# Four convolution chunks of the next image moved from the mix stretch to the plane stretch, in a two-layer convolution kernel

## The chip, the cores and the metric

The kernel runs on one core of a Trainium2 chip. That core has TensorE (PE, matmuls), VectorE (DVE), ScalarE (ACT), GpSimd (POOL) and SyncE (SP, which here only issues DMAs; ACT issues DMAs too). The metric is the device time of one execution in microseconds, lower is better. Of the kernel before, three runs gave 4189.39, 4195.71 and 4215.41 us; the median, 4195.71 us, is the time before.

## What is computed

Two layers in a row on `x` of shape (16, 64, 224, 224) in float32, each with a residual:

```python
x = x + conv3x3(group_norm(x), weight, bias)          # 64 -> 64 channels, masks on the weights
v = group_norm(x)
a = dw_vertical_31(dw_horizontal_31(v[:, :16]))       # 16 channels, one 31-tap filter each way
y = concat(a, v[:, 16:])
x = x + gelu(conv1x1(y))                              # 64 -> 64 channels
```

The group norm has 32 groups of two channels, over the whole picture, so the first layer needs statistics of all of `x` of an image before its first convolution, and the second layer needs statistics of all of the first layer's result.

## The kernel before, in words

An image lies on 128 partitions: 64 channels of its upper half (112 rows) and 64 of its lower half. It is worked in 28 **chunks** of 4 rows of each half (128 x 896 elements). The first layer's result of an image stays in SBUF in `x1`. The sixteen images run through a loop of two stretches, written in the same way on every engine (`images`, L154): `between(n)` and then `phase(n)`. The first 14 images (n = 0 to 13) are iterations of a hardware loop, images 14 and 15 are written out behind it.

- **`between(n)`, the stretch between the phases.** First the statistics of `x1` of image n are closed (L874 to L894: `bn_aggr`, group averages by small matmuls with `gavg`, a power on POOL, a Newton step, at the end the copy of `bc`). Then 16 **planes** (channels) go through the two 31-tap filters: a plane is read back from DRAM (`s_dram`, buffer `zt`, four deep, L317), normalised by ACT (`plane_norm`, L451), filtered by PE (`vertical`, L641 and L643), turned by an ACT copy (`plane_turn`, L457), filtered again (`horizontal`), given its bias by DVE (`plane_out`, L901) and written to DRAM (L461). Meanwhile DVE takes the first 12 of the 28 chunk statistics of image n + 2 (`chunk_stats`, L678; `SB = 12`), whose loads SP issues between those of the planes (L325). PE does one convolution chunk of the next image here, chunk 1 (L628).
- **`phase(n)`, the mix stretch**, 28 steps j. For image n: the 1x1 convolution (`mix_chunk`, L571) reads `x1`, ACT takes GELU from PSUM (`gelu`, L414 and L416), DVE adds the residual (`add`, L807), SP stores (L226). For image n + 1, at the same step j: PE convolves chunk j + 2 (`conv_chunk`, L549), DVE evacuates chunk j into the same rows of `x1` (`conv_out`, L815 and L818; it waits for `add(j)`) and takes its statistics (L826), ACT normalises chunk j + 3 in float16 and float32 (`norm`, L357 and L360) and DVE forms the float16 remainder (`rest`, L781). For image n + 2: DVE takes the statistics of chunk j + 12.

The order on each engine is the order of this code; there is no scheduler. What limits the run-ahead: `xt` holds 7 chunks of `x` (`XS = 7`), and a slot is loaded anew when its chunk has been evacuated (`load_x`, L214); the mix of images before the last has one pair of PSUM banks (L171), so `mix_chunk(j + 1)` waits for `gelu(j)`, and two result buffers `gt`, so `gelu(j + 2)` waits for the store of chunk j. The last image has two bank pairs and four buffers. Before a mix the split channels of its four rows have to come back from DRAM (`load_d`, L390, every fourth step), and `restore` (L399) puts the unfiltered channels back for the residual.

A statistics chunk k from 4 on may be loaded when chunk k - 4 has been counted (`stat_used`, L209). SP issues in order, so this wait holds whatever stands behind it:

```python
for c in range(SPLIT - 4):
    sp.wait_ge(va_done, n * SPLIT + c + 1)
    load_plane(c + 4)
    if stats and c + 4 < SB + 1:
        load_stats(sp, n + 2, c + 4, both)
```

## Time and profile before

| | us |
|---|---|
| median of three runs | 4195.71 (4189.39 to 4215.41) |
| the profiled execution, its own time | 4200.12 |
| its span, first to last instruction | 4197.9 |
| PE busy | 3417.4 (81%) |
| DVE busy | 3131.0 (75%) |
| ACT busy | 2186.4 (52%) |
| POOL busy | 17.8 (0%) |
| mean granted TensorE clock | 0.923 of full |

The profile's page gives shares over the whole span; a loop iteration consists of stretches with different limits, so the page alone doesn't tell what one stretch is worth. The time line of an engine, and the table of stretches, are read for one iteration, image 5, which begins with the closing of its statistics at 1551.5 us, and for images 14 and 15, which run without some of the work.

### The profile page before, as it was taken

The page shows a single profiled execution, that of the slowest core. Times are in us where ns is not written, and L with a number is a line of the kernel's source. Part 1 is how long each engine was busy: PE and PEld are TensorE (multiplying, and loading weights), DVE is VectorE, ACT ScalarE, POOL GpSimd, SP SyncE. Part 2 cuts the span into 40 slices and gives each one's busy share as a digit, 9 for nine tenths or more (in the row PEclk, how much of TensorE's full clock was granted, in tenths as well). Part 3 has the DMA queues.
Part 4 walks back from the last instruction along what each step waited for, and adds up shares of the span by engine and source line. Part 5 has one row for each costly group of instructions (what it writes and reads, how often), then busy time and mean ns, then how long its engine had stood idle before and what let it go on. Part 6 is the DMA issues. An engine that isn't in the chain of part 4 may idle for free.

```text
span 4197.9 us, 150687 instructions
## 1 busy us (share of the span) xinstructions
PE 3417.4 (81%) x60162; PEld 2528.2 (60%) x60162; DVE 3131.0 (75%) x4937; ACT 2186.4 (52%) x2845; POOL 17.8 (0%) x36
## 2 busy tenths in 40 slices
PE   1897969879797887969879698787978879699885
PEld 1665656656566565656656566565656656567572
DVE  6777959778595876959779596786959769587773
ACT  1335636455463655646456464555636556465555
POOL 0000000000000000000000000000000000000000
PEclk9999989999898999989989899998989989899996
DMA  8859889797897979879788897978879798796767
GB/s 211 214 133 231 216 201 244 206 226 211 209 237 192 246 188 232 227 195 248 199 226 215 201 244 202 230 205 217 234 185 252 187 228 226 194 249 175 187 167 213
DMA packets 414663, 892.52 MB, mean 213 GB/s; under 512 B 85317, under 2 KB 209349, under 8 KB 410309
## 3 DMA queue, kind: packets, MB, share of 16 engines
q1 hardware_dynamic: 252580, 574.98, 51.5%
q10 hardware_dynamic: 161312, 307.08, 30.4%
q8 instruction: 507, 8.31, 0.9%
q14 instruction: 264, 2.15, 0.2%
HBM read 569.77 MB, written 311.95 MB: 210 GB/s over the span
## 4 chain that ended last, share of the span: by engine, by line
issue 90%; DMA 3%; PE 2%; DVE 1%; ACTq 1%; ACT 1%; SPq 1%; POOL 0%; POOLq 0%; DVEq 0%
DMA x<-s_x_split 1%; PE ps L549 1%; DMA gt<-in_x 1%; ACTq L399 1%; PE ps L641 1%; PE ps L643 0%; PE ps L571 0%; ACT gt L416 0%; SPq L238 0%; DMA out_y<-xs 0%; DVE st L678 0%; DMA s_dw_out<-dwt 0%; DMA x<-s_dw_out 0%; DVE x L818 0%; POOL v L336 0%
## 5 line engine op out<-in xcount | busy, mean ns | idle before, releaser
L549 PE MATMUL ps<-zh,wt 64*64 64x448 f16 (+1 forms) x34560 | 1861.9, 342 | 128.0 <-DVE x L818 71.1
L549 PEld LDWEIGHTS ps<-zh,wt 64*64 64x64 f16 x34560 | 1241.7, 108 | 649.5 <-issue 356.2
L549 PE MATMUL ps<-zl,wt 64*64 64x448 f16 (+1 forms) x17280 | 1088.7, 340 | 3.7 <-issue 3.7
L807 DVE SCALAR_TENSOR_TENSOR gt<-gt,v,x 128x896 f32<-128x896 f32 x434 | 498.1, 1148 | 436.0 <-ACT gt L416 235.0
L571 PE MATMUL ps<-x,w1n 64*64 64x448 f32 x3584 | 489.8, 610 | 379.7 <-ACT gt L416 220.7
L549 PEld LDWEIGHTS ps<-zl,wt 64*64 64x64 f16 x17280 | 655.3, 108 | 170.8 <-issue 10.6
L414 ACT ACTIVATE gt<-ps,v 128x448 f32<-128x448 f32 x434 | 275.4, 635 | 872.2 <-issue 408.7
L818 DVE SCALAR_TENSOR_TENSOR x<-ps,v,xt 64x448 f32<-64x448 f32 x896 | 612.2, 683 | 13.3
L357 ACT ACTIVATE zh<-xt,v 128x896 f16<-128x896 f32 x448 | 509.3, 1137 | 214.2 <-PE ps L549 128.9
L416 ACT ACTIVATE gt<-ps,v 64x448 f32<-64x448 f32 x868 | 546.3, 629 | 11.1
L826 DVE BATCH_NORM_STATS2 st<-x 128x6 f32<-128x448 f32 x896 | 516.5, 618 | 15.5
L360 ACT ACTIVATE z<-xt,v 128x896 f32<-128x896 f32 x448 | 501.6, 1120 | 0.0
L781 DVE TENSOR_TENSOR zl<-z,zh 128x896 f16<-128x896 f32 x448 | 482.6, 1077 | 6.4 <-ACT z L360 6.4
L571 PEld LDWEIGHTS ps<-x,w1n 64*64 64x64 f32 x3584 | 143.3, 143 | 517.5 <-issue 494.8
L678 DVE BATCH_NORM_STATS2 st<-xs 128x6 f32<-128x448 f32 (+1 forms) x692 | 394.9, 615 | 76.5 <-DMA xs<-in_x 75.8
L901 DVE TENSOR_TENSOR dwt<-ps,dbias 112x448 f32<-112x448 f32 x256 | 159.2, 622 | 262.6 <-PE ps L643 159.5
L451 ACT ACTIVATE zt<-zt,bc 112x448 f32<-112x448 f32 x256 | 191.2, 759 | 280.1 <-DMA zt<-s_x_split 250.2
L641 PE MATMUL ps<-toe,zt 112*112 112x127 f32 x1024 | 232.0, 312 | 100.2 <-ACT pa L457 60.2
L815 DVE SCALAR_TENSOR_TENSOR x<-ps,v,xt 128x448 f32<-128x448 f32 x448 | 301.5, 673 | 11.3 <-PE ps L549 2.3
L641 PEld LDWEIGHTS ps<-toe,zt 112*112 112x112 f32 x1024 | 168.6, 203 | 119.5 <-ACT pa L457 78.0
L641 PE MATMUL ps<-toe,pa 112*112 112x127 f32 x1024 | 204.9, 282 | 30.1 <-DVE dwt L901 29.9
L643 PE MATMUL ps<-toe,zt 112*112 112x127 f32 x1024 | 219.1, 300 | 0.0
(95 smaller groups left out, 1397.9 us busy)
## 6 DMA issues: line engine op xcount, KB each, us to landing
out_y<-gt SPq DMA_DIRECT2D x868, 224.0 KB, 3.4
xs<-in_x SPq DMA_DIRECT2D x692, 224.0 KB, 5.0
xt<-in_x SPq DMA_DIRECT2D x454, 224.0 KB, 4.0
xt<-in_x ACTq DMA_DIRECT2D x442, 224.0 KB, 5.0
s_x_split<-x ACTq DMA_DIRECT2D x896, 56.0 KB, 3.7
zt<-s_x_split SPq DMA_DIRECT2D x256, 196.0 KB, 6.0
s_dw_out<-dwt ACTq DMA_DIRECT2D x256, 196.0 KB, 2.8
x<-s_dw_out ACTq DMA_DIRECT2D x224, 224.0 KB, 6.0
```

Source lines behind the costliest of these rows:

```text
L357: nc.scalar.activation(zh[:, ring(c), 1:W + 1], xt[:, c % XS], ACT.Identity, bias=col(NB1), scale=col(R1)).then_inc(zh_done, 1)
L360: nc.scalar.activation(z32[:, c % 2], xt[:, c % XS], ACT.Identity, bias=col(NB1), scale=col(R1)).then_inc(z32_done, 1)
L416: ins = nc.scalar.activation(flat(g[halves[h], 2:4]), ps[halves[1 - h], b + 1, 0:N], ACT.Gelu, bias=v[halves[h], BU:BU + 1], scale=1.0)
L549: ins = nc.tensor.matmul(ps[tile_of(h, g), conv_bank(c) + g, e * W:(e + nr) * W], wt[halves[h], hl, 3 * ky + kx, :], zz[halves[h], row:row ...
L571: ins = nc.tensor.matmul(ps[tile_of(h, g), mix_bank(n, j) + g, 0:N], w1n[halves[h], :], x1[halves[h], r:r + 2, :], start=True, stop=True)
L641: nc.tensor.matmul(o[:, m * H:m * H + BAND], planes[0][:, m * HH:(m + 1) * HH], band[:, PAD:TW], start=(m == 0), stop=False, skip_group_ch ...
L678: ins = dve_.bn_stats(st1[:, bass.ds(2 * k + r, 1), :].rearrange("p a s -> p (a s)"), chunk[:, 2 * r:2 * r + 2, :])
L781: dve_.tensor_tensor(zl[:, ring(c), 1:W + 1], z32[:, c % 2], zh[:, ring(c), 1:W + 1], ALU.subtract).then_inc(zl_done, 1)
L807: dve_.scalar_tensor_tensor(result(n, j), result(n, j), col(B0), x1[:, BL * j:BL * j + BL, :], ALU.add, ALU.add).then_inc(sum_done, 1)
L815: dve_.scalar_tensor_tensor(flat(x1[:, r:r + 2, :]), ps[:, b, 0:N], col(SOUT), flat(xt[:, j % XS, 0:2, :]), ALU.mult, ALU.add)
L818: ins = dve_.scalar_tensor_tensor(flat(x1[half, r + 2:r + 4, :]), ps[halves[1 - h], b + 1, 0:N], v[half, SOUT:SOUT + 1], flat(xt[half, j % ...
L826: ins = dve_.bn_stats(st2[:, 2 * j + r, :], x1[:, BL * j + 2 * r:BL * j + 2 * r + 2, :])
```

## The change

Four chunks (2 to 5) of the next image's convolution, and the evacuation of chunks 0 to 3, go from the mix stretch to the stretch between. What they need goes with them.

- PE: `conv_chunk` is cut into three parts by row of the kernel (`conv_part`, 36 matmuls each). In `between`, chunk 1 stands behind the group averages, with the matmuls for `bc` between its second and third part; chunks 2 to 5 stand in parts between `vertical(c + 2)` and `horizontal(c)` for c with c % 4 < 3. In the mix stretch PE starts its convolutions at step 4 with chunk 6.
- DVE: `early_out(0)` to `early_out(3)` evacuate those chunks in place, into the `xt` slot of the chunk, since `x1` still holds image n, and take their statistics there. The first two, with `rest` of chunks 3 and 4, stand ahead of the first four chunk statistics of image n + 2. In the mix stretch steps 0 to 3 have no evacuation and no `rest`.
- POOL: `tensor_copy` of the four chunks from `xt` to `x1` in the mix stretch, each after `add(c)`; a new semaphore `moved` releases the `xt` slot and `save`.
- ACT: `norm` of chunks 3 to 6 in `between`; `plane_turn` is an Identity activation instead of a copy. SP loads both halves of x chunks 7 to 10.
- `SB` goes from 12 to 16: sixteen chunk statistics of image n + 2 in `between` instead of twelve.

```diff
-    SB = 12
+    SB = 16
+    E = 4
...
+                if mix and conv:
+                    for c in range(E):
+                        at = pool.snap(moves, min_val=2, max_val=NI * CH + 2)
+                        pool.wait_ge(evac_done, (n + 1) * CH + c + 1 + EV0)
+                        pool.wait_ge(sum_done, at)
+                        pool.reg_add(moves, moves, 1 if c < E - 1 else CH - E + 1)
+                        nc.gpsimd.tensor_copy(x1[:, BL * c:BL * c + BL, :], xt[:, c]).then_inc(moved, 1)
...
             def between(n, conv, stats):
-                if conv:
-                    conv_chunk(n + 1, 1)
                 group(g2_step, G2_STEPS * n + 2, g2_mm, 2, mv[:, 1, 0:1])
                 group(g2_step, G2_STEPS * n + 5, g2_mm, 3, col(VE2))
+                if conv:
+                    for q in range(2):
+                        conv_part(n + 1, 1, q, [])
...
+                if conv:
+                    conv_part(n + 1, 1, 2, [])
...
                     if c + 2 < SPLIT:
                         vertical(c + 2)
+                    if conv and c % 4 < 3:
+                        conv_part(n + 1, 2 + c // 4, c % 4, [])
                     horizontal(c)
...
+                def early_out(c):
+                    conv_out(n + 1, c, xt[:, c])
+                    x1_stats(n + 1, c, xt[:, c])
+
+                if conv:
+                    early_out(0)
+                    rest(n + 1, 3)
+                    early_out(1)
+                    rest(n + 1, 4)
                 if stats:
                     for k in range(4):
                         chunk_stats(n + 2, k)
                 for c in range(SPLIT):
                     plane_out(c)
+                    if conv and c % 4 == 3 and 2 + c // 4 < E:
+                        early_out(2 + c // 4)
+                    if conv and c in (3, 7):
+                        rest(n + 1, 5 + c // 4)
                     if stats and c + 4 < SB:
                         chunk_stats(n + 2, c + 4)
...
+                if conv:
+                    load_x(act, n + 1, XS - 1, (1,))
+                    norm(n + 1, 3)
+                    norm(n + 1, 4)
                 act.wait_ge(g2_step, G2_STEPS * (n + 1))
...
-                nc.scalar.copy(flat(pa[:, c % 4]), ps[0:HH, 4 + c % 2, 0:N]).then_inc(pa_done, 1)
+                nc.scalar.activation(flat(pa[:, c % 4]), ps[0:HH, 4 + c % 2, 0:N], ACT.Identity).then_inc(pa_done, 1)
```

PE, in `between` of a loop iteration, from the third `vertical` on; `L641` and `L643` are the filter matmuls (`zt` vertical, `pa` horizontal). Before:

```order
L641 MATMUL ps<-toe,zt 112x127 [waits pa_done]
L643 MATMUL ps<-toe,zt 112x127
L641 MATMUL ps<-toe,zt 112x127
L643 MATMUL ps<-toe,zt 112x127
L641 MATMUL ps<-toe,pa 112x127 [waits dw_done,pa_done]
```

And now, where the filter lines are L683 and L685 and L582 is a convolution part:

```order
L683 MATMUL ps<-toe,zt 112x127 [waits pa_done]
L685 MATMUL ps<-toe,zt 112x127
L683 MATMUL ps<-toe,zt 112x127
L685 MATMUL ps<-toe,zt 112x127
L566 REGISTER_ALU [waits zh_done]
L529 REGISTER_ALU [waits evac_done,zl_done]
L582 MATMUL ps<-zh,wt 64x448 x24
L582 MATMUL ps<-zl,wt 64x448 x12
L683 MATMUL ps<-toe,pa 112x127 [waits dw_done,pa_done]
```

Between the two filters of a step stand 36 matmuls of another shape, at twelve of the sixteen steps.

DVE, in `between`, from the copy of `bc` that releases the planes on ACT. Before:

```order
L894 COPY bc<-ps 128x32
L673 ISA
L678 BN_STATS st<-xs 128x6 [waits s_in0]
L678 BN_STATS st<-xs 128x6
L678 BN_STATS st<-xs 128x6 [waits s_in1]
```

And now:

```order
L940 COPY bc<-ps 128x32
L836 ISA
L838 SCALAR_TENSOR_TENSOR xt<-ps,v,xt 128x448 [waits conv_done]
L841 SCALAR_TENSOR_TENSOR xt<-ps,v,xt 64x448 x2
L847 REGISTER_ALU
L849 BN_STATS st<-xt 128x6 [waits evac_done]
L849 BN_STATS st<-xt 128x6
L825 TENSOR_TENSOR zl<-z,zh 128x4x224 [waits z32_done,zh_done,conv_top]
L836 REGISTER_ALU
```

The same five rows (evacuation, statistics, remainder) follow once more for chunk 1, and only then the first chunk statistic of image n + 2, which before stood directly behind `bc`.

DVE, at the start of the mix stretch, from `add(1)` on. Before:

```order
L807 SCALAR_TENSOR_TENSOR gt<-gt,v,x 128x896 [waits r_in1,gelu_done]
L673 ISA
L678 BN_STATS st<-xs 128x6 [waits s_in0]
L678 BN_STATS st<-xs 128x6
L813 REGISTER_ALU [waits sum_done]
L815 SCALAR_TENSOR_TENSOR x<-ps,v,xt 128x448 [waits conv_done]
L818 SCALAR_TENSOR_TENSOR x<-ps,v,xt 64x448 x2
L824 REGISTER_ALU
L826 BN_STATS st<-x 128x6 [waits evac_done]
```

And now:

```order
L869 SCALAR_TENSOR_TENSOR gt<-gt,v,x 128x896 [waits r_in1,gelu_done]
L717 ISA
L722 BN_STATS st<-xs 128x6 [waits s_in0]
L722 BN_STATS st<-xs 128x6
L867 REGISTER_ALU
L869 SCALAR_TENSOR_TENSOR gt<-gt,v,x 128x896 [waits r_in2,gelu_done]
```

In steps 0 to 3 an `add` is followed by one chunk statistic and then by the next `add`.

## Rows read from the trace of the kernel before

**Rows 1.** The aggregates that open each image, by line L876: count and starts.

```profile
L876 DVE BATCH_NORM_AGGREGATE mv<-st x16: 1666/1672/1673, 280.3 to 4066.7; 128x2 f32<-128x336 f32 x16
```

**Rows 2.** Table of stretches: opening, planes, five adds; then images 14 and 15.

```profile
core 0: us, PE busy (x) PEld busy (x) DVE busy (x) ACT busy (x) POOL busy (x), PEclk, DMA share, GB/s
1551.50:1567.00 15.50, 8.40 (x118) 5.82 (x119) 6.85 (x26) 2.17 (x3) 0.55 (x1) 0.80 0.76 174
1567.00:1607.50 40.50, 32.82 (x256) 30.43 (x256) 20.03 (x35) 17.90 (x31) 0.00 (x0) 0.95 0.88 229
1622.90:1656.60 33.70, 30.14 (x560) 19.76 (x564) 30.66 (x45) 23.23 (x29) 0.00 (x0) 0.86 0.98 258
3854.20:3883.90 29.70, 29.70 (x256) 29.59 (x256) 9.37 (x15) 18.56 (x31) 0.00 (x0) 0.94 0.61 171
3898.00:3935.10 37.10, 33.62 (x612) 22.25 (x616) 26.97 (x37) 26.57 (x34) 0.00 (x0) 0.85 0.81 189
4119.60:4133.00 13.40, 10.10 (x48) 2.23 (x48) 4.52 (x5) 8.40 (x14) 0.00 (x0) 0.50 0.78 187
```

**Rows 3.** Time line of ACT: table load, then first three GELUs (start, length, idle before).

```profile
1564.82 1.28 ACT L451 ACT_TABLE_LOAD   x1 [21.71 <-DVE bc L894]
...
1620.83 0.63 ACT L414 ACTIVATE gt<-ps,v 128x448 f32<-128x448 f32 x1
...
1626.07 0.64 ACT L414 ACTIVATE gt<-ps,v 128x448 f32<-128x448 f32 x1 [1.14 <-issue]
...
1631.12 0.63 ACT L414 ACTIVATE gt<-ps,v 128x448 f32<-128x448 f32 x1 [0.95 <-issue]
```

**Rows 4.** Line L317, first four plane loads of image 5: issue and landing.

```profile
L317 SPq DMA_DIRECT2D zt<-s_x_split x4: 457/465/1174, 1557.7 to 1559.2; - x4
...
DMA to landing us min/median/max: 6.2/6.3/6.4
```

**Rows 5.** Time line of PE, prologue: convolution parts and wide matmuls in turn.

```profile
219.37 0.38 PE L586 MATMUL ps<-toe,ones 112*112 112x127 f32 x2
219.58 0.38 PE L588 MATMUL ps<-toe,ones 112*112 112x127 f32 x2
219.89 1.33 PE L549 MATMUL ps<-zh,wt 64*64 64x448 f16 x24
...
221.62 1.32 PE L549 MATMUL ps<-zh,wt 64*64 64x224 f16 x36
...
223.34 1.32 PE L549 MATMUL ps<-zh,wt 64*64 64x448 f16 x24
...
225.16 0.47 PE L586 MATMUL ps<-toe,ones 112*112 112x127 f32 x2
225.47 0.38 PE L588 MATMUL ps<-toe,ones 112*112 112x127 f32 x2
```

**Rows 6.** Time line of DVE: first two chunk statistics behind `bc`.

```profile
1564.62 2.19 DVE L678 BATCH_NORM_STATS2 st<-xs 128x6 f32<-128x448 f32 x4
```

**Rows 7.** Time line of SP: loads of chunk statistics 4 (two).

```profile
1569.97 1.21 SPq L212 DMA_DIRECT2D xs<-in_x  x2
```

**Rows 8.** Time line of DVE: adds 9, 13, 17 and 21 of image 5.

```profile
1683.46 1.15 DVE L807 SCALAR_TENSOR_TENSOR gt<-gt,v,x 128x896 f32<-128x896 f32 x1 [1.66 <-DMA x<-s_x_split]
...
1710.66 1.15 DVE L807 SCALAR_TENSOR_TENSOR gt<-gt,v,x 128x896 f32<-128x896 f32 x1 [1.97 <-DMA x<-s_x_split]
...
1737.35 1.15 DVE L807 SCALAR_TENSOR_TENSOR gt<-gt,v,x 128x896 f32<-128x896 f32 x1 [1.45 <-DMA x<-s_x_split]
...
1758.80 1.15 DVE L807 SCALAR_TENSOR_TENSOR gt<-gt,v,x 128x896 f32<-128x896 f32 x1
```

**Rows 9.** Time line of PE: a mix in the mix stretch's start.

```profile
1623.06 1.77 PE L571 MATMUL ps<-x,w1n 64*64 64x448 f32 x8 [4.56 <-ACT gt L416]
```

**Rows 10.** POOL's only recurring instruction, by line L336: min, median, max ns.

```profile
L336 POOL TENSOR_TENSOR v<-v x32: 549/550/555, 72.3 to 4070.9; 128x1 f32<-128x1 f32 x32
```

More of the change, by code:

```diff
@@ L214, in load_x @@
         def load_x(eng, m, c, hs):
-            eng.wait_ge(evac_done, m * CH + c + 1)
+            if XS <= c < XS + E and not (isinstance(m, int) and m == 0):
+                eng.wait_ge(moved, E * (m - 1) + c - XS + 1)
+            else:
+                eng.wait_ge(evac_done, m * CH + c + 1)
             for h in hs:
@@ L291, in phase @@
                         if j + 6 < CH:
-                            load_x(sp, m, j + 6, (0,))
+                            if not mix or j:
+                                load_x(sp, m, j + 6, both if mix and j <= E else (0,))
                         elif stats:
@@ L326, in between @@
                         load_stats(sp, n + 2, c + 4, both)
+                if stats:
+                    for k in range(SPLIT, SB + 1):
+                        load_stats(sp, n + 2, k, both)
             images(sp, phase, between)
@@ L379, in save @@
             def save(m, c):
-                act.wait_ge(evac_done, m * CH + c + 1 + EV0)
+                if c < E and not (isinstance(m, int) and m == 0):
+                    act.wait_ge(moved, E * (m - 1) + c + 1)
+                else:
+                    act.wait_ge(evac_done, m * CH + c + 1 + EV0)
                 for h in range(2):
@@ L424, in phase @@
                         if j + 3 < CH:
-                            norm(m, j + 3)
+                            if not mix or j + 3 >= XS:
+                                norm(m, j + 3)
                         elif stats:
@@ L431, in phase @@
                             norm_edge(m, 0)
-                    if conv and j:
+                    if conv and mix and 2 <= j < E + 2:
+                        save(m, j - 2)
+                    if conv and j > (E if mix else 0):
                         save(m, j - 1)
                     if conv and j + 6 < CH:
-                        load_x(act, m, j + 6, (1,))
+                        if not mix or j > E:
+                            load_x(act, m, j + 6, (1,))
                     elif conv and stats:
@@ L469, in between @@
                         plane_norm(c + 3)
+                    if conv and c in (2, 6):
+                        norm(n + 1, 5 + c // 4)
                     if c >= 3:
@@ new lines, in conv_part @@
+            def conv_part(m, c, q, late):
+                big = m * CH + c
+                if q == 0:
+                    at = turn(convs, NI * CH + EV0)
+                    pe.wait_ge(zh_done, big + 1)
+                    pe.wait_ge(zl_done, big + 1 + ZL0)
+                    if c in (0, CH - 1):
+                        pe.wait_ge(edge_zl[c == 0], m + 1)
+                    wait_turn(evac_done, at, convs)
+                if q == 2 and c < CH - 1:
+                    at = turn(tails, NI * CH + ZL0 + 2)
+                    pe.wait_ge(zh_done, big + 2)
+                    wait_turn(zl_done, at, tails, 2 if c == CH - 2 else 1)
+                ky = ((1, 0, 2) if c % 4 == 0 else (0, 1, 2))[q]
+                for t, (hl, zz, ee) in enumerate(((0, zh, eh), (1, zh, eh), (0, zl, el))):
+                    for kx in range(3):
+                        for h, g in TILES:
+                            for edge, row, nr, e in pieces(c, h, g, ky):
+                                if edge:
+                                    late.append((hl, ee, ky, kx, h, g, e))
+                                    continue
+                                ins = nc.tensor.matmul(
+                                    ps[tile_of(h, g), conv_bank(c) + g, e * W:(e + nr) * W],
+                                    wt[halves[h], hl, 3 * ky + kx, :], zz[halves[h], row:row + nr, kx:kx + W],
+                                    start=(q == 0 and t == 0 and kx == 0), stop=(q == 2 and t == 2 and kx == 2),
+                                    skip_group_check=True)
+                if ky == 0:
+                    ins.then_inc(conv_top, 1)
+                if q == 2:
+                    for hl, ee, ky, kx, h, g, e in late:
+                        ins = nc.tensor.matmul(ps[tile_of(h, g), conv_bank(c) + g, e * W:(e + 1) * W],
+                                               wt[halves[h], hl, 3 * ky + kx, :], ee[halves[h], kx:kx + W],
+                                               start=False, stop=True, skip_group_check=True)
+                    ins.then_inc(conv_done, 1)
@@ L562, in mix_chunk @@
+            def conv_chunk(m, c):
+                late = []
+                for q in range(3):
+                    conv_part(m, c, q, late)
             def mix_chunk(n, j):
@@ L609, in phase @@
                 for j in range(CH):
-                    if conv and j + 2 < CH:
+                    if conv and j + 2 < CH and not (mix and j < 4):
                         conv_chunk(m, j + 2)
```

83 lines of the change are left out of this document (29 added, 54 removed).

## Prediction

> **What bounds the kernel now.** First the starts of the aggregates: sixteen, from 280.3 to 4066.7 us; image 14's is one period before the last, and fourteen loop iterations take about 254 us each [rows 1]. So the change is worth fourteen times what it does to one iteration, plus image 14, plus nothing for image 15 and the prologue. Then the table of stretches, for image 5 [rows 2]. Opening, 15.5 us: all engines are mostly idle. Planes, 40.5 us: PE is busy for 32.8 of them and the DMA share is 0.88. Image 14 runs the same 16 planes without statistics loads in 29.7 us with PE busy all the time; that is PE's own need, and the other 10.8 us are waits for transfers. The first five adds of the mix stretch, 33.7 us: DVE is busy 30.7, the DMA share is 0.98, so two limits lie close together there. Last the time line of DVE in the rest of the mix stretch [rows 8]: four steps with statistics take 27.2 us (add 9 to add 13), four without 21.45 (add 17 to add 21). There DVE sets the pace, with a wait for a restored chunk every fourth step.
>
> So the change moves PE work into a stretch where PE has 7.7 us to spare, and takes DVE work out of one where DVE is the limit. The question is whether what comes out is more than what goes in.
>
> **Opening: -1.5 us.** The first plane is normalised behind a table load of 1.28 us that ACT can only start with `bc`, after 21.71 us of idleness [rows 3]. Now norm(3) stands ahead of the wait, takes the load on itself, and ACT does it while it would idle. `bc` itself comes earlier, since two parts of chunk 1 instead of three lie ahead of its matmul. But the first plane's load is issued at 1557.7 and lands after 6.2 to 6.4 us, at 1563.9 to 1564.1, with a further x chunk ahead of it on SP now [rows 4]. The first normalisation was at 1564.82 + 1.28 = 1566.1; with half a microsecond more for the load it is at about 1564.6. Bounds: 0 (the load lands later in a fuller queue) and -2.6.
>
> **Planes: +15.5 us.** Twelve parts of 36 matmuls come in. A part between two of its like takes 223.34 - 221.62 = 1.72 us [rows 5]; twelve take 20.6. Each stands between filter matmuls of another shape, and the prologue shows such a change both ways: from the last part to the first wide matmul 225.16 - 223.34 = 1.82, so 0.10 over a part; that first pair then takes 0.31 instead of 0.21 (225.47 - 225.16 against 219.58 - 219.37), 0.10 more; and back 0.31 again (219.89 - 219.58), 0.10 more [rows 5]. That is 0.30 a round trip, 3.6 for twelve. The Trainium skill, TensorEngine Tiling (Array Packing), section Key Properties, says the same of the kind: changing the tiling mode drains the engine. It gives no time; with the rule left out the stretch would cost 3.6 us less, and the rows agree with the rule.
>
> PE's own need was 29.7 us at a granted clock of 0.94 [rows 2], so up to 1.8 us of it is the price of the lower of its two levels, 1.2 instead of 2.4 GHz, after an idle start. Now the third part of chunk 1 ends shortly before the first vertical; I take 1.4 off.
>
> Then a wait that is easy to overlook. The loads of statistic 4 stand on SP between the plane loads and wait until statistic 0 has been counted. Before, DVE counted statistics 0 and 1 right behind `bc`, from 1564.62 on [rows 6], and SP issued the loads at 1569.97, when vertical(0) let it go [rows 7]. Now two evacuations with their statistics and remainders stand ahead. One such set is a DVE step without chunk statistics less its add: 21.45 / 4 - 1.15 = 4.2 us [rows 8], two are 8.4. With `bc` some 2 us earlier, statistic 0 is counted at about 1572, so SP's later plane loads start 2 us later than before while the first vertical is 1.5 us earlier. Plane 5's load lands some 6 us after that, and ACT, which takes things in order, has norm(5) behind it and the turn that horizontal(3) needs behind both. Bounds 0 and 5, taken 3. For the rest of the planes 3.4 to 3.7 us of PE work a step leave the transfers (0.88 busy at steps of 2.5) time enough; I add 0.5.
>
> Sum: 29.7 - 1.4 + 20.6 + 3.6 + 3.0 + 0.5 = 56.0 us against 40.5. Bounds 50.9 and 61. The 8 us DVE and ACT work of evacuations 2 and 3 and norms 5 and 6 is hidden by PE, which is longer at each step; without that cover it would cost at most those 8.
>
> From the last plane to the first add nothing is changed: the round trip through DRAM and the second table load remain, and neither PE nor DVE gets any of the moved work there.
>
> **Mix stretch, first five adds: -3.7 us.** Without the evacuations DVE is no longer the limit, but the pace is not free. GELUs follow each other at 5.24 and 5.05 us (1620.83, 1626.07, 1631.12) [rows 3], and this is a chain that has no convolution in it: mix at the low clock 1.77 [rows 9], issue of the restore about 0.95 and the GELU in three pieces of 0.63, with one bank pair, so that none overlaps the next. Five of them are 25.6 us, and at the fifth the restore lands behind the big loads of `load_d`, so that the add lags its GELU by some 4 us more: about 30.0 against 33.7. The transfers say no less: 258 GB/s over 33.7 us are 8.7 MB [rows 2]; without x chunk 6 (0.46 MB) and two saves (0.23 MB) 8.0 MB remain, 31 us at that rate. Bounds 0 and -6. That is the heart of it: a step without convolution costs almost what one with it cost.
>
> POOL's copies: before, POOL has only a 128 x 1 operation of 0.55 us [rows 10]; a DVE pass over 128 x 896 is 1.15 [rows 8]. I take 1.2 and a bound of 5. Chunk c's copy is wanted by an x load that norm(7) needs about 20 us after the first add, so even at the bound nothing waits. If it were not covered, SP would hold the stores behind it.
>
> **Rest of the mix stretch: -5.5 us.** Four steps lose their chunk statistic: 27.2 - 21.45 = 5.75 us [rows 8], of which PE may keep some: three parts of 1.72 and a mix at the higher clock, half of 1.77 [rows 9], are some 6.0 us a step, 24.2 for four, which would leave 3.0. DVE's extra work at the end of the stretch has given PE time so far; I take 5.5. Bounds -3.0 and -6.
>
> **Sum.** An iteration: -1.5 + 15.5 - 3.7 - 5.5 = +4.8, fourteen times +67. Image 14 has no statistics loads, so no SP wait and no saving of statistics: planes 53.0 against 29.7, +23.3; its first five adds took 37.1 us [rows 2], about 30 now, -7.1; opening -1: +15.2. Together +82 us on the profiled execution's 4200.1, which lies 0.1% above the median of the runs: **4282 us**, 2.1% slower.
>
> **Rivals.**
> - *Plane loads not late.* SP's wait costs nothing since the transfers catch up: -3.0 - 0.5 an iteration, 4282 - 49 = 4233. For it: the queue is idle just before. Against it: ACT's order. Chance 0.20.
> - *PE hides the shape changes too*: a further -3.6 in fifteen images, 4179. The prologue's rows speak against it. Chance 0.08.
> - *Faster.* The mix-only steps run as in the last image, where four adds take 13.4 us (4119.6 to 4133.0) [rows 2] instead of about 22: -8.6 in fifteen images, 4153. It decides if a step falls below 4.7 us, where the mix stretch gives back the planes' 4.8. Against it: that image has two bank pairs, four buffers and no x or statistics loads. Chance 0.06.
> - *Transfers bound the planes again.* Nine statistics loads cost 10.8 us before, 1.2 each; four more at that price add 4.8 an iteration: 4349. Against it: a step is a third longer now. Chance 0.10.
> - *Copies hold the adds.* A copy of 1.2 us in front of each of 60 adds gives 72 us more, 4354; but the next add comes some 5 us after the copy is released. The Trainium skill, SBUF — State Buffer, section Who interferes with whom, states such a mechanism: a DVE instruction with two SBUF inputs and a GpSimd instruction that reads SBUF lock each other out. No row of before has the two side by side. Chance 0.02.
>
> **How the numbers follow.** The forecast keeps 0.54; its own range, from the bounds taken half way, is +0.6 to +9 an iteration and +12 to +18 for image 14, 4220 to 4345. To hold 8 in 10 the range reaches down over 4233 to 4190 and leaves out the faster case, the lower rival and half of the upper ones. About 1% (42 us, so 4154 and 4238) is what a measurement of this kernel can tell from no change. Slower by over 1%: most of the forecast (0.48), the two upper rivals (0.12) and half of 4233 (0.10), 0.70. Faster by over 1%: 0.07. Within: 0.23.
>
> **What would show it.** In the table of stretches after: planes of 53 to 58 us with PE busy above 90% (right), or under 51 (shape changes hidden); a gap of PE of some 3 us near horizontal(3), released by ACT's turn; first five adds in about 30 us at a granted clock near 0.5; four steps from add 12 on at 21 to 24 us; a POOL copy near 1.2 us. Wrong if the GELUs of the first steps follow at 4 us or less, or if the planes show DMA waits throughout.

## The result, and the profile after

The changed kernel takes **4310.33 us** (median, 4302.77 to 4313.35) against 4196.84 us of the kernel before in the same comparison: ratio 1.0261, 95% interval 1.0225 to 1.0297. It is slower by 2.6%; the forecast was 4282 us.

The sixteen aggregates again divide the time. A loop iteration takes 261.57 us instead of 254.44, +7.13, which is +100 us for fourteen; image 14 takes 237.9 instead of 224.3. The table gives means over the fourteen iterations, from the starts in the time lines of both kernels (first vertical filter, last filter's end, adds 0, 5, 12 and 16, next aggregate), in us:

| stretch | before | after | measured | forecast |
|---|---|---|---|---|
| aggregate to first vertical | 15.33 | 14.55 | -0.8 | -1.5 |
| planes | 40.66 | 54.57 | +13.9 | +15.5 |
| gap, last filter to add 0 | 15.51 | 15.38 | -0.1 | 0 |
| add 0 to add 5 | 34.45 | 31.28 | -3.2 | -3.7 |
| add 5 to add 12 | 46.21 | 46.94 | +0.7 | |
| add 12 to add 16 | 27.52 | 23.72 | -3.8 | |
| add 16 to next aggregate | 74.76 | 75.14 | +0.4 | |
| rest of the mix stretch (last three rows) | | | -2.7 | -5.5 |
| iteration | 254.44 | 261.57 | +7.1 | +4.8 |

The same for one iteration, image 5 of the changed kernel, in the table of stretches (opening, planes, gap, first five adds, adds 12 to 16; columns as in [rows 2]):

```profile
core 0: us, PE busy (x) PEld busy (x) DVE busy (x) ACT busy (x) POOL busy (x), PEclk, DMA share, GB/s
1588.80:1603.10 14.30, 9.46 (x118) 5.82 (x118) 8.14 (x27) 6.48 (x7) 0.55 (x1) 0.69 0.95 221
1603.10:1657.10 54.00, 53.92 (x724) 42.84 (x724) 38.81 (x67) 22.24 (x35) 0.00 (x0) 0.97 0.80 209
1657.10:1672.50 15.40, 1.77 (x8) 0.34 (x8) 0.61 (x2) 3.17 (x4) 0.00 (x0) 0.56 0.71 123
1672.50:1703.90 31.40, 15.42 (x108) 5.20 (x112) 14.38 (x20) 14.58 (x21) 3.73 (x4) 0.51 0.88 223
1751.00:1774.70 23.70, 22.65 (x484) 18.35 (x479) 22.08 (x32) 16.20 (x20) 0.00 (x0) 1.00 0.79 211
```

In the planes (second row) PE is now busy for 53.92 of 54.00 us, where it was for 32.82 of 40.50, and the DMA share has fallen from 0.88 to 0.80 [rows 2]: PE is the limit there. In the first five adds (fourth row) PE is busy for 15.42 of 31.40 us and DVE for 14.38, both half of before: neither sets the pace any more, and yet the stretch is only 3 us shorter. In the gap (third row) PE works for 1.77 of 15.40 us.

PE's time line inside the planes, with a convolution part (L582) between filter matmuls (L683 and L685; start, length, what is worked on):

```profile
1610.73 0.38 PE L683 MATMUL ps<-toe,zt 112*112 112x127 f32 x2
1610.94 0.38 PE L685 MATMUL ps<-toe,zt 112*112 112x127 f32 x2
1611.25 1.33 PE L582 MATMUL ps<-zh,wt 64*64 64x448 f16 x24
1612.42 0.74 PE L582 MATMUL ps<-zl,wt 64*64 64x448 f16 x12
1613.09 0.47 PE L683 MATMUL ps<-toe,pa 112*112 112x127 f32 x2
1613.39 0.38 PE L685 MATMUL ps<-toe,pa 112*112 112x127 f32 x2
...
1614.70 0.38 PE L685 MATMUL ps<-toe,zt 112*112 112x127 f32 x2
1615.01 1.33 PE L582 MATMUL ps<-zh,wt 64*64 64x448 f16 x24
```

A part takes 1613.09 - 1611.25 = 1.84 us, 0.12 over the 1.72 among its like; the pair behind it 0.30 and the pair ahead of the next part 0.31 where 0.21 to 0.22 is usual (the first two lines). That is 0.30 to 0.31 us for a change of matmul shape there and back (a round trip), as [rows 5] had shown.

The chain in the mix-only steps: PE's mix, the three GELU starts on ACT, and two adds on DVE (in brackets the idle time before, and what ended it):

```profile
1677.81 1.77 PE L610 MATMUL ps<-x,w1n 64*64 64x448 f32 x8 [3.47 <-ACT gt L441]
...
1675.66 0.63 ACT L439 ACTIVATE gt<-ps,v 128x448 f32<-128x448 f32 x1 [3.33 <-issue]
1680.66 0.63 ACT L439 ACTIVATE gt<-ps,v 128x448 f32<-128x448 f32 x1 [3.08 <-issue]
1685.47 0.63 ACT L439 ACTIVATE gt<-ps,v 128x448 f32<-128x448 f32 x1 [2.89 <-PE ps L610]
...
1677.92 1.15 DVE L869 SCALAR_TENSOR_TENSOR gt<-gt,v,x 128x896 f32<-128x896 f32 x1 [4.29 <-DMA x<-s_x_split]
1683.43 1.15 DVE L869 SCALAR_TENSOR_TENSOR gt<-gt,v,x 128x896 f32<-128x896 f32 x1 [3.30 <-DMA x<-s_x_split]
```

Each mix waits for the GELU before it and runs at the low clock (granted clock 0.51 in this stretch); the GELUs follow at 5.00 and 4.81 us, and each add waits 3 to 4 us for its restored chunk.

### The profile page after: what moved, and what is told of

It is laid out like the page before. It is cut to its first block and busy times, and to the rows that moved or that the text cites. A ratio compares the mean times of both kernels' runs of the same rounds, so it can differ in the third digit from the quotient of the medians.

```text
span 4311.5 us, 150867 instructions
## 1 busy us (share of the span) xinstructions
PE 3485.3 (81%) x60162; PEld 2474.4 (57%) x60162; DVE 3134.4 (73%) x4937; ACT 2187.1 (51%) x2845; POOL 73.7 (2%) x96
## 5 line engine op out<-in xcount | busy, mean ns | idle before, releaser
L582 PE MATMUL ps<-zh,wt 64*64 64x448 f16 (+1 forms) x34560 | 1882.8, 345 | 50.0 <-DVE x L841 41.2
L582 PEld LDWEIGHTS ps<-zh,wt 64*64 64x64 f16 x34560 | 1219.4, 109 | 564.8 <-issue 254.1
L582 PE MATMUL ps<-zl,wt 64*64 64x448 f16 (+1 forms) x17280 | 1089.9, 341 | 4.0 <-issue 4.0
L610 PE MATMUL ps<-x,w1n 64*64 64x448 f32 x3584 | 543.5, 675 | 576.3 <-ACT gt L441 419.8
L582 PEld LDWEIGHTS ps<-zl,wt 64*64 64x64 f16 x17280 | 646.2, 108 | 184.1 <-issue 16.2
L379 ACT ACTIVATE zh<-xt,v 128x896 f16<-128x896 f32 x448 | 508.8, 1136 | 261.6 <-PE ps L582 175.5
L841 DVE SCALAR_TENSOR_TENSOR x<-ps,v,xt 64x448 f32<-64x448 f32 x776 | 530.3, 683 | 11.5
L382 ACT ACTIVATE z<-xt,v 128x896 f32<-128x896 f32 x448 | 501.5, 1119 | 0.0
L849 DVE BATCH_NORM_STATS2 st<-x 128x6 f32<-128x448 f32 x776 | 447.1, 618 | 13.4
L722 DVE BATCH_NORM_STATS2 st<-xs 128x6 f32<-128x448 f32 (+1 forms) x636 | 362.6, 614 | 60.7 <-DMA xs<-in_x 60.1
L838 DVE SCALAR_TENSOR_TENSOR x<-ps,v,xt 128x448 f32<-128x448 f32 x388 | 261.9, 675 | 15.9 <-PE ps L591 7.5
L683 PE MATMUL ps<-toe,zt 112*112 112x127 f32 x1024 | 213.2, 292 | 47.4 <-ACT zt L484 45.3
L683 PE MATMUL ps<-toe,pa 112*112 112x127 f32 x1024 | 210.7, 287 | 0.0
L685 PE MATMUL ps<-toe,zt 112*112 112x127 f32 x1024 | 210.1, 289 | 0.0
L490 ACT ACTIVATE pa<-ps 112x448 f32<-112x448 f32 x256 | 135.9, 531 | 121.6 <-PE ps L685 119.9
```

The source lines that it names most:

```text
L379: nc.scalar.activation(zh[:, ring(c), 1:W + 1], xt[:, c % XS], ACT.Identity, bias=col(NB1), scale=col(R1)).then_inc(zh_done, 1)
L382: nc.scalar.activation(z32[:, c % 2], xt[:, c % XS], ACT.Identity, bias=col(NB1), scale=col(R1)).then_inc(z32_done, 1)
L582: ins = nc.tensor.matmul(ps[tile_of(h, g), conv_bank(c) + g, e * W:(e + nr) * W], wt[halves[h], hl, 3 * ky + kx, :], zz[halves[h], row:row ...
L610: ins = nc.tensor.matmul(ps[tile_of(h, g), mix_bank(n, j) + g, 0:N], w1n[halves[h], :], x1[halves[h], r:r + 2, :], start=True, stop=True)
L683: nc.tensor.matmul(o[:, m * H:m * H + BAND], planes[0][:, m * HH:(m + 1) * HH], band[:, PAD:TW], start=(m == 0), stop=False, skip_group_ch ...
L722: ins = dve_.bn_stats(st1[:, bass.ds(2 * k + r, 1), :].rearrange("p a s -> p (a s)"), chunk[:, 2 * r:2 * r + 2, :])
```

## The experiments

Ratios are to the kernel before, with 95% intervals; the changed kernel stands at 1.0261. Stretches are means over the fourteen iterations, as above.

**Statistics alone, and convolution alone.** First the kernel before with `SB = 16`:

```diff
-    SB = 12
+    SB = 16
...
+                if stats:
+                    for k in range(SPLIT, SB + 1):
+                        load_stats(sp, n + 2, k, both)
```

> The statistics move alone: the kernel before with sixteen chunk statistics in the stretch between instead of twelve, no convolution chunk moved. The prediction's accounts: four more statistics loads cost the planes up to 1.2 us each there, 0 to +4.8 us an iteration, and the mix stretch saves 3.0 to 5.5, in sum -5.5 to +1.8, 4120 to 4222 us. Theory after the trace: the planes of the kernel before are limited by transfers, so they pay nearly the full 4.8, and the mix stretch saves 2.7 to 5.5: 4187 to 4226 us, the planes of image 5 near 45 us. Rival (transfers have room in the planes): planes at 40.5, 4120 to 4160 us, and then the statistics are the part of the change to keep.

Measured: 4205.47 us, 1.0007 (0.9992 to 1.0022). Then the changed kernel with `SB = 12`:

> The convolution move alone: twelve chunk statistics in the stretch between, as before, all the rest as changed. Theory (PE is the limit in the plane stretch): planes stay at 54 to 55 us, and the later steps of the mix stretch lose the 2.7 to 3.8 us that four steps without a statistic saved: 14 x 2.7 = 38 to 14 x 3.8 = 53 us more, 4348 to 4363 us. Rival (transfers limit the planes, sixteen statistics instead of twelve are part of the 54): planes at 49 to 50 us, and with the loss in the mix stretch 4280 to 4300 us.

Measured: 4364.8 us, 1.0395 (1.0365 to 1.0424), just over the 4348 to 4363 expected. The planes of image 5, first with the statistics alone, then with the convolution alone:

```profile
1571.70:1614.60 42.90, 36.27 (x256) 33.79 (x256) 24.25 (x43) 17.98 (x31) 0.00 (x0) 0.86 0.95 258
```

```profile
1619.60:1673.60 54.00, 53.96 (x724) 43.16 (x724) 34.42 (x58) 22.46 (x35) 0.00 (x0) 0.97 0.67 176
```

Statistics alone: planes 45.18 us in the mean (+4.5, four statistics at 1.1 each; image 5, shown, is a short one), adds 12 to 16 23.61 (-3.9), sum nothing. Here PE is idle for 6.6 of image 5's 42.9 us, ACT waits 19.5 us for plane loads, and the DMA share is 0.95: transfers limit, though this run moves the counting on DVE together with the loads and doesn't part the two. Convolution alone: planes 54.42, the same as with sixteen statistics, at a DMA share of 0.67; adds 12 to 16 go back to 27.30. So behind PE's 54 us the four statistics are free, and the whole loss in the planes is PE's. The rival "transfers bound the planes again" falls.

**Whole chunks instead of parts.** Four shape changes there and back instead of twelve.

```diff
-                    if conv and c % 4 < 3:
-                        conv_part(n + 1, 2 + c // 4, c % 4, [])
+                    if conv and c % 4 == 2:
+                        conv_chunk(n + 1, 2 + c // 4)
```

> Whole chunks instead of parts: chunks 2 to 5 each stand in one piece of 108 matmuls between two plane filters, so PE changes its matmul shape 4 times and back in the plane stretch instead of 12 times. Theory (PE is the limit in the plane stretch, and each change there and back costs the 0.31 us that the trace of the changed kernel shows): eight round trips fewer, 8 x 0.31 = 2.5 us an image, in fifteen images 37 us: 4310 - 37 = 4273 us, the plane stretch of image 5 at 51.5 us instead of 54.0. Rival (the changes are hidden in other waits, PE's busy time is only how the trace draws it): 4310 us, planes at 54. A further loss is possible where a whole chunk of 5.2 us holds up the turn of a plane: then PE shows a gap behind the chunk and the gain is smaller.

Measured: 4321.95 us, 1.0295 (1.0265 to 1.0325): nothing gained. Image 14, which has no statistics loads, has its planes 2.5 us shorter (52.4 to 49.9), the eight round trips to the tenth; the loop's planes are 55.20, +0.6. From the first vertical to the last filter PE is idle for 2.6 us in the mean over the iterations, in the changed kernel for 0.2. Image 5 shows why. PE in this kernel, around the third horizontal filter:

```profile
1615.66 0.38 PE L685 MATMUL ps<-toe,pa 112*112 112x127 f32 x2
1618.20 0.47 PE L683 MATMUL ps<-toe,zt 112*112 112x127 f32 x2 [2.16 <-ACT pa L490]
...
1619.25 0.63 PE L683 MATMUL ps<-toe,pa 112*112 112x127 f32 x2
```

ACT and SP at that place, in the same kernel:

```profile
1609.63 1.75 SPq L215 DMA_DIRECT2D xs<-in_x  x2
1611.48 0.52 SPq L327 DMA_DIRECT2D zt<-s_x_split  x1
...
1614.91 0.76 ACT L484 ACTIVATE zt<-zt,bc 112x448 f32<-112x448 f32 x1 [6.67 <-DMA zt<-s_x_split]
1615.58 1.12 ACT L379 ACTIVATE zh<-xt,v 128x896 f16<-128x896 f32 x1
1616.60 1.12 ACT L382 ACTIVATE z<-xt,v 128x896 f32<-128x896 f32 x1
1617.62 0.52 ACT L490 ACTIVATE pa<-ps 112x448 f32<-112x448 f32 x1
```

This is the prediction's chain step by step: SP waits for the count of a statistic until 1609.63, issues that statistic's two loads, and only at 1611.48 the plane load; ACT waits 6.67 us for it, then does norm(5) (L379 and L382), then the turn (L490) that PE waits for; filters behind the wait run 0.63 long instead of 0.38 until 1622.2. In the changed kernel the same loads were as late:

```profile
1609.01 1.97 SPq L215 DMA_DIRECT2D xs<-in_x  x2
1611.08 0.52 SPq L327 DMA_DIRECT2D zt<-s_x_split  x1
...
1614.46 0.76 ACT L484 ACTIVATE zt<-zt,bc 112x448 f32<-112x448 f32 x1 [6.55 <-DMA zt<-s_x_split]
```

but there PE had three parts and their shape changes to do, and never ran dry.

**Statistics ahead of the early evacuations**, first in the changed kernel, then with whole chunks:

```diff
-                if conv:
-                    early_out(0)
...
                 if stats:
                     for k in range(4):
                         chunk_stats(n + 2, k)
+                if conv:
+                    early_out(0)
...
```

> The four chunk statistics 0 to 3 stand ahead of the two early evacuations, their statistics and their remainders on DVE, as they stood directly behind the copy of bc before. Step of the prediction: SP waits for the count of statistic 0 and loads the later planes late, 3.0 us an iteration; then fourteen times 3 us come back, 4310 - 42 = 4268 us. Theory after the trace (PE never idles in the plane stretch, so nothing there is late): 4310 us within 0.3%.

Measured: 4297.96 us, 1.0231 (1.0202 to 1.0260), planes 54.66: no gain in the planes, as expected there.

> Whole chunks and, with them, the four statistics ahead of the early evacuations. With whole chunks alone image 14 (no statistics) came out 2.5 us shorter, eight round trips as forecast, but the loop's planes got 0.6 us longer: in image 5 PE waits 2.16 us for the turn of plane 3, which stands on ScalarE behind a plane load that landed at 1614.9, and runs at the lower clock for 3 us behind that wait. Theory: that load was late because SP held it behind the count of statistic 0 (to 1609.63 us), the step of the prediction that cost nothing in the changed kernel, where the convolution parts filled that time. Then this kernel gets the 2.5 us of the round trips back in every image: planes at 51 to 52.5 us, 4310 - 15 x 2.5 = 4273 us, at best 4255. Rival: the whole chunk of 5.2 us ahead of horizontal(2) makes the gap by itself, whatever SP does: 4305 to 4322 us, planes at 54 to 55.

Measured: 4276.17 us, 1.0171 (1.0146 to 1.0196), planes 52.92, a little over the 51 to 52.5 expected; in image 5 PE no longer waits for ACT's turn, and in the mean it is idle for 1.1 us instead of 2.6. The two edits that gained nothing alone give 0.9% together, 2.63 us an iteration, of which 1.65 lie in the planes: behind the twelve shape changes lay the wait that the prediction had counted beside them. The two terms are not a sum; the larger hides the other.

**Two of the four chunks in the gap.**

```diff
-                    if conv and c % 4 < 3:
+                    if conv and c < 8 and c % 4 < 3:
                         conv_part(n + 1, 2 + c // 4, c % 4, [])
                     horizontal(c)
+                if conv:
+                    for c in (4, 5):
+                        conv_chunk(n + 1, c)
```

> Chunks 2 and 3 in parts between the planes as in the changed kernel, chunks 4 and 5 whole behind the last horizontal filter, where PE waits for the planes' way through DRAM (9.3 us idle until the first mix in image 5 of the changed kernel). Theory (PE limits the planes of the changed kernel): six parts less bring PE's need to 29.7 + 1.7 + 6 x 2.03 = 43.6 us, so that transfers limit again, at the 45.2 us that sixteen statistics alone gave; two chunks are 10.6 us in a gap of 9.3, +1.3; an iteration 261.6 - 9.4 + 1.3 = 253.5 us, image 14 9 us shorter: 4310 - 122 = 4188 us, range 4165 to 4205. Rival (the gap is no free place, because the chunks there delay the first mix by their full 10.6 us): 261.6 - 9.4 + 10.6, 4327 us.

Measured: 4220.93 us, 1.0035 (1.0020 to 1.0050), above the 4165 to 4205 expected and far below the rival's 4327. Planes and gap of image 5:

```profile
1572.70:1620.50 47.80, 42.92 (x494) 36.62 (x498) 38.82 (x66) 22.07 (x35) 0.00 (x0) 0.96 0.89 233
1620.50:1636.50 16.00, 11.30 (x243) 7.49 (x242) 0.64 (x2) 3.17 (x4) 0.00 (x0) 0.98 0.72 129
```

Two chunks, some 10 us of PE work, make the gap 0.9 us longer in the mean (16.28 against 15.38); the planes lose 7.1. The place was the dear part of the change. The planes came out at 47.51, 2.3 over my estimate; PE is not full there (42.92 of 47.80): it waits 3.1 us for DVE's `plane_out` and 1.8 us for ACT's turn. What held those two is not settled.

**Statistics in the gap**, in the kernel before:

```diff
-                    if stats and c + 4 < SB + 1:
+                    if stats and c + 4 < 13:
                         load_stats(sp, n + 2, c + 4, both)
+                if stats:
+                    for k in range(13, SB + 1):
+                        load_stats(sp, n + 2, k, both)
```

(with `SB = 16`, and the counts of 13 to 15 behind the last `plane_out` in the same way)

> The kernel before with sixteen statistics, of which 13 to 15 are loaded behind the last plane load and counted behind the last plane, in the gap, instead of between the planes. The statistics alone gave 4.5 us longer planes and 3.9 us less in steps 12 to 16, no change in sum. Theory (they cost the planes because of the transfers ahead of plane loads): planes at 41 to 42 us, the gap 0 to 2 us longer, the mix stretch 3.9 us shorter: an iteration 0 to 3.5 us shorter, 4148 to 4197 us. Rival (four loads of 0.46 MB at 230 to 260 GB/s, 7 to 8 us, hold up the planes' own store and load in the gap): gap 20 us or more, 4205 to 4260 us.

Measured: 4190.15 us, 0.9967 (0.9947 to 0.9987). Planes 43.56, gap 15.61, adds 12 to 16 23.79. Better than between the planes, but three loads moved away won back 1.6 us of 4.5, not all.

**The restore ahead of the filtered rows.** In the changed kernel, every fourth step:

```diff
-                        if j % DG == 0 and j // DG + 2 < CH // DG:
-                            load_d(j // DG + 2)
                         if j + 1 < CH:
                             gelu(j + 1)
+                        if j % DG == 0 and j // DG + 2 < CH // DG:
+                            load_d(j // DG + 2)
```

> The changed kernel with one order changed on ScalarE: in every fourth step the load of the next sixteen filtered rows is issued behind the restore and the GELU of the next chunk instead of ahead of them. In the changed kernel the adds 5, 9, 13 and 17 come 9.71, 9.08, 7.64 and 7.17 us after the one before, the others 5.2 to 6.3 us. Theory (the restore lands late because it stands behind that load in the same queue): up to 10 us an iteration come back; some of it is lost again, since PE has used up its lead by add 25; 5 to 10 us an iteration, 4160 to 4235 us. Rival (the restore is late whatever the order, since all transfers share the engines at a share of 0.99 there): 4300 to 4310 us.

Measured: 4271.86 us, 1.0165 (1.0136 to 1.0193); an iteration 3.45 us shorter, under the 5 to 10 expected; the time lies between both ranges. Adds 1, 2 and 5 of image 5:

```profile
1658.01 1.15 DVE L869 SCALAR_TENSOR_TENSOR gt<-gt,v,x 128x896 f32<-128x896 f32 x1 [4.54 <-DMA x<-s_x_split]
1665.11 1.15 DVE L869 SCALAR_TENSOR_TENSOR gt<-gt,v,x 128x896 f32<-128x896 f32 x1 [4.89 <-DMA x<-s_x_split]
...
1682.34 1.13 DVE L869 SCALAR_TENSOR_TENSOR gt<-gt,v,x 128x896 f32<-128x896 f32 x1
```

Add 5 has lost its wait, and the step to it falls from 9.71 to 6.60 us; but add 2 now comes 7.43 us behind add 1 instead of 5.45, and the step from 5 to 6 takes 7.79 instead of 6.29. The load still delays a restore, now the next one: from issue to landing the restore of chunk 5 takes 6.5 us in the mean instead of 9.2, but that of chunk 2 takes 6.1 instead of 3.7.

**The filtered rows in halves**, in the kernel before:

```diff
-                        if j % DG == 0 and j // DG + 2 < CH // DG:
-                            load_d(j // DG + 2)
                         if j + 1 < CH:
                             gelu(j + 1)
+                        if j % 2 == 0 and j // DG + 2 < CH // DG:
+                            load_d(j // DG + 2, (j % DG // 2,))
```

> The kernel before, with the load of sixteen filtered rows in two halves, one for each half of the picture, at steps 4k and 4k + 2 and behind the GELU of the next chunk, instead of both ahead of it at step 4k. In the kernel before adds 5, 9, 13 and 17 come 8.74, 8.48, 8.65 and 8.08 us after the one before, where 6.29 and 5.36 are usual: 9.9 us an image. In the changed kernel, with the whole load behind the GELU, 3.4 us came back, since a part of the wait went to the add after. Theory (the add waits for a restore that stands behind up to 0.46 MB in its queue; half of it fits in the step's slack): 5 to 9.9 us in each of 16 images, 4200 less 80 to 158, 4042 to 4120 us. Rival (moved, not removed): 3.4 us an image, 4145 us or more.

Measured: 4127.07 us, 0.9856 (0.9810 to 0.9902). The time lies between the 4042 to 4120 expected and the rival's 4145. An iteration is 4.95 us shorter, just under the 5 to 9.9 expected. Adds 5, 9, 13 and 17 follow at 6.68, 6.38, 6.36 and 6.29 us instead of 8.74, 8.48, 8.65 and 8.08; that is 8.2 us less, of which the steps from add 1 to 2 (7.99 instead of 6.29), 10 to 11 (7.84 instead of 6.28) and 14 to 15 (6.89 instead of 6.28) take 3.9 back. The wait of every fourth step was about half removed and half moved. The edit also puts the load behind the GELU; what the halving gives by itself no run parts from that.

**A second pair of banks in the first steps.** In the changed kernel:

```diff
-            return 4 + 2 * (j % 2) if last(n) else 4
+            return 4 + 2 * (j % 2) if last(n) or j < 6 else 4
```

(the count for which `mix_chunk` waits is adapted)

> The changed kernel with a second pair of PSUM banks for the mixes of steps 0 to 5, so that a mix no longer waits for the GELU of the chunk before it. In the changed kernel the GELUs of the first steps follow at 5.24, 5.04, 4.82, 4.91 and 5.03 us, each 0.1 to 0.3 us behind the issue of its restore, which stands behind its mix, which waits for the GELU before. Theory: with the mix off that chain the next limit lies close behind: a result buffer comes free a store after its add (add 2 to 3 us behind the GELU's start, add 1.15, store 0.2 to issue, 4 to 5 to land), 8 to 9.5 us for two steps, 4.0 to 4.7 a step; a gain of 0.3 to 0.9 us in four steps of fifteen images, 4255 to 4295 us. Rival (the faster case of the prediction: steps run at the last image's pace of 3.35 us): four steps by 1.7, 4210 us. Rival (the restore, not the bank, sets the pace): 4300 to 4310 us.

Measured: 4262.05 us, 1.0159 (1.0123 to 1.0195). Steps 0 to 3 take 3.01, 4.14, 5.73 and 5.27 us instead of 5.56, 5.45, 5.37 and 5.18. The third to fifth GELU of image 5:

```profile
1661.36 0.63 ACT L439 ACTIVATE gt<-ps,v 128x448 f32<-128x448 f32 x1 [3.68 <-DMA out_y<-gt]
...
1666.24 0.63 ACT L439 ACTIVATE gt<-ps,v 128x448 f32<-128x448 f32 x1 [2.96 <-DMA out_y<-gt]
...
1670.63 0.63 ACT L439 ACTIVATE gt<-ps,v 128x448 f32<-128x448 f32 x1 [2.48 <-DMA out_y<-gt]
```

Now the store of the result buffer ends each wait: the two buffers are the next limit, at nearly the same pace (the GELUs follow at 5.33, 4.84 and 5.79 us in the mean). The bank bought 3.9 us in the first two steps, of which add 5 (10.67 us after add 4 instead of 9.71) takes 1.0 back; an iteration is 3.5 us shorter.

**All together, and the same without the convolution.**

> The convolution move with what the other runs found: chunks 2 and 3 whole between planes, chunks 4 and 5 whole in the gap behind the last plane, statistics 0 to 3 ahead of the early evacuations, statistics 13 to 15 loaded and counted behind the planes, two bank pairs in steps 0 to 5, the filtered rows loaded in halves behind the GELUs. Theory (each place takes work while its own limit is not reached, and the gains add up): from the iteration of 255.6 us with two chunks in the gap, planes 2 to 4 us less, the banks 3.5, the halves 3.4 to 5: 243 to 247 us, in sum 4040 to 4100 us. Rival (the gains are one gain: with less waiting in the first steps PE or VectorE is the limit over the whole mix stretch, and what one step gives the next takes): 4110 us or more.

Measured: 4119.09 us, 0.9783 (0.9750 to 0.9817).

> The kernel before without any convolution moved: sixteen statistics with 13 to 15 behind the planes, and the filtered rows loaded in halves behind the GELUs. The halves alone gave 4127 us, these statistics alone 0.8 us an iteration. Theory (the two meet in different stretches and add up): 4127 - 11 = 4116 us, 4100 to 4127. Rival (they meet in steps 12 to 16, where the one takes the waits in which the other's work lay): 4127 to 4140 us. Beside the run with everything together this shows what the move of the convolution itself is worth where its place is free.

Measured: 4162.36 us, 0.9912 (0.9878 to 0.9947). With everything together the rival held: the gains are not a sum. In the second run neither did: 4162 lies above the rival's 4127 to 4140 as well, and not for the rival's reason, since steps 12 to 16 kept their gain (22.36 us instead of 26.07). With everything together (image 5: planes, gap, first five adds)

```profile
1540.00:1586.00 46.00, 43.75 (x494) 39.31 (x498) 34.37 (x57) 22.89 (x35) 0.00 (x0) 0.90 0.90 242
1586.00:1602.90 16.90, 12.42 (x251) 7.78 (x250) 3.79 (x7) 3.25 (x5) 0.00 (x0) 1.00 0.61 115
1602.90:1631.50 28.60, 10.58 (x64) 2.84 (x68) 14.76 (x21) 14.62 (x21) 3.73 (x4) 0.51 0.92 244
```

the first five adds take 27.18 us in the mean, 7.3 less than before, but the planes stay at 46.29, +5.6. An iteration is 249.50 us, against 249.49 with the halves alone; the intervals of the two ratios touch. So what is moved here is not shown to gain anything over the halves alone. Against the same without the convolution it does, 0.9783 to 0.9912 with intervals apart; the better places, the second bank pair and the order of the statistics are in this difference together. And sixteen statistics, worth 0.8 us an iteration alone, cost 1.4 beside the halves (250.92). Why that is so is not settled: the planes pay 3.5 us, steps 12 to 16 return 3.7, and 1.3 are lost behind add 16.

## Why the forecast held, and where its steps were off

The side and the main mechanism were right: PE work that did not fit went into the planes at its own price, and a step without convolution costs almost what one with it cost. An iteration came out 2.3 us over the forecast, fourteen times 32 us, and image 14 1.6 under (+13.6 against +15.2). Part of the nearness is luck: the rest of the mix stretch was 2.8 us dearer than forecast, and the planes were 1.6 us cheaper.

**Planes, right with two errors that offset each other.** 29.7 + 12 x 1.72 + 12 x 0.31 = 54.1 us, and 54.0 was measured in image 5. I had taken 1.4 off for the low clock and put 3.5 on for late loads. In the loop the first did not come: in image 5 the verticals start at full rate and fall back within 2 us, and the planes' mean granted clock is 0.97, so (1 - 0.97) x 54 = 1.6 us are still paid. The verticals of image 5, then the planes of image 14, where it did come (granted clock 1.00, 52.4 us):

```profile
1603.11 0.47 PE L683 MATMUL ps<-toe,zt 112*112 112x127 f32 x2 [2.25 <-ACT zt L484]
1603.41 0.38 PE L685 MATMUL ps<-toe,zt 112*112 112x127 f32 x2
1603.63 0.38 PE L683 MATMUL ps<-toe,zt 112*112 112x127 f32 x2
...
1604.59 0.63 PE L683 MATMUL ps<-toe,zt 112*112 112x127 f32 x2
1605.01 0.63 PE L685 MATMUL ps<-toe,zt 112*112 112x127 f32 x2
```

```profile
3950.20:4002.60 52.40, 52.38 (x727) 41.52 (x724) 24.26 (x38) 22.04 (x35) 0.00 (x0) 1.00 0.38 102
```

In image 5 the pairs of matmuls (L683, L685) are 0.22 us apart at first, behind the change of shape (0.30), and 0.42 from 1604.59 to 1606.70. The second, SP's wait, was real but hidden: the loads were late as described, and PE had its parts to do meanwhile, so that the gap of some 3 us that I had named as a sign did not come. In its effect on the planes this is the rival with loads that are not late (chance 0.20), by another mechanism. The step that failed is the addition of the wait to PE's work; whole chunks, with less to hide it, brought the wait out. The shape change is shown by its absence: image 14 with eight round trips less is 2.5 us shorter, 0.31 each. By the Trainium skill, TensorEngine Tiling (Array Packing), section Key Properties, a change of tiling mode drains the engine; the trace agrees in that a change costs time, 0.31 us there and back for this pair of shapes, and doesn't show the draining itself. The bounds that I gave for the planes, 50.9 and 61, are not what my terms add up to: with the clock's 1.8 off and no late loads they give 52.1, with nothing off and a wait of 5 they give 59.4. What was measured lies inside both.

**Opening, -0.8 instead of -1.5.** `bc` came 3 us earlier, but plane 0 landed 13.63 us after the aggregate instead of 11.50 (means over the iterations): its load was issued 1.0 us later, behind the further x chunk, and was 1.1 us longer on the way, at a DMA share of 0.95 instead of 0.76 [rows 2] in image 5. I had allowed half a microsecond for this; the measured value lies midway between my forecast and the bound of 0 that I gave for it. My reading that all engines are mostly idle there was wrong for PE, which is busy for 8.40 of 15.50 us [rows 2]; nothing in the sum hung on it.

**First five adds, -3.2 instead of -3.7.** The GELUs at 5.24, 5.04, 4.82, 4.91 and 5.03 us are the chain as worked out, 25.0 us for five. That the bank is its first limit, and the result buffers a second one close behind, is shown by the second pair of banks.

**Rest of the mix, -2.7 instead of -5.5: the mis-sized term.** It lies just outside my bounds of -3.0 and -6. 5.75 us came from two foursomes of steps in [rows 8], of which one holds a wait for a restored chunk (add 13, 1.97 us idle) and the other, ending at add 21, holds none. Four steps alike differ by 4 x (6.29 - 5.36) = 3.7, and 3.8 and 3.9 were measured. Of this another 1.1 is lost at the step from add 24 to 25 (5.44 to 6.53 us in the mean, 5.36 to 8.92 by iteration). Image 3 of the changed kernel has one of the longer ones, 7.85 us; PE's mix of chunk 25, ACT's issue of its restore, and adds 24 and 25:

```profile
1037.23 0.93 PE L610 MATMUL ps<-x,w1n 64*64 64x448 f32 x8
...
1038.64 1.90 ACTq L424 DMA_DIRECT2D x<-s_x_split  x2
...
1036.56 1.14 DVE L869 SCALAR_TENSOR_TENSOR gt<-gt,v,x 128x896 f32<-128x896 f32 x1
1044.41 1.15 DVE L869 SCALAR_TENSOR_TENSOR gt<-gt,v,x 128x896 f32<-128x896 f32 x1 [2.41 <-DMA x<-s_x_split]
```

PE makes mix 25 only 0.7 us after add 24 has begun, without an idle moment of its own just before it; its lead over DVE is used up, as the lower bound of -3.0 supposed. In the mean mix 25 starts 0.3 us behind add 24, where it started 0.15 ahead of it; the restore is also longer on the way, 4.7 us instead of 3.6, and why is left open. So is the +0.7 from add 5 to add 12, of which 0.6 lie at add 9 (8.48 to 9.08 us).

**POOL's copies** were never in the way:

```profile
L362 POOL COPY x<-xt 128x896 f32<-128x896 f32 x60 | 55.9, 932 | 1415.1 <-DVE gt L869 1415.1
```

0.93 us each (I took 1.2). What POOL waits for is always an add, no add overlaps a copy in this kernel, and the trace has nothing that waited for one.

## What to carry to other kernels

Before work is moved, look for the stretch where its engine is idle and nothing else waits for the same resource: here two convolution chunks cost 7.1 us between the planes and 0.9 us in the gap right behind them. Two costs that lie at the same time on different engines are a maximum, not a sum, so removing the larger one shows the other, and gains found one by one need not add up. When two groups of steps are compared to price a difference, make sure that each holds the same number of the waits that recur.

## What the chip showed besides

Where the adds came close together, a POOL copy and an add ran side by side. In the kernel with everything together, the first two adds of image 5 and POOL's copy of the first chunk:

```profile
1602.94 1.15 DVE L875 SCALAR_TENSOR_TENSOR gt<-gt,v,x 128x896 f32<-128x896 f32 x1 [13.09 <-ACT gt L441]
1604.77 1.41 DVE L875 SCALAR_TENSOR_TENSOR gt<-gt,v,x 128x896 f32<-128x896 f32 x1 [0.68 <-ACT gt L441]
...
1604.30 0.93 POOL L362 COPY x<-xt 128x896 f32<-128x896 f32 x1 [75.32 <-DVE gt L875]
```

The add that begins inside the copy takes 1.41 us instead of 1.15. In that kernel fifteen adds overlap a copy, by 0.46 us in the mean, and take 1.40 us in the mean; the other 433 take 1.15, and the copies stay at 0.93. The Trainium skill, SBUF — State Buffer, section Who interferes with whom, states that a DVE instruction with two SBUF inputs contends with a GpSimd instruction that reads SBUF; the trace agrees that it does. The same section of the Trainium skill calls the ports that the two share an exclusive lock. An add locked out until the copy ends would lose the whole 0.46 us, an estimate from these means; it lost 0.25, so the trace does not bear out a full lock here.
